# Triangle product: operand buffers of 4 channels instead of 8, and attention's semaphores given back

**Profiler page.** How to read it: one execution, slowest core, us unless ns; L and a number is a source line. 1 busy time by engine, 2 the same in 40 slices (tenths; PEclk the granted TensorE clock), 3 DMA queues, 4 the chain that set the end, 5 groups by cost and what they waited for, 6 DMA issues and landing times. The chain is left out here.

```text
span 4652.8 us, 121302 instructions
## 1 busy us (share of the span) xinstructions
PE 4122.8 (89%) x35360; PEld 3284.5 (71%) x35360; DVE 3103.8 (67%) x10981; ACT 3231.0 (69%) x6214; POOL 1889.9 (41%) x3120
## 2 busy tenths in 40 slices
PE   6999999999999999997999669999769995799997
PEld 4666666666666666665777569989657784799986
DVE  4555555555555555555999408887979992388888
ACT  4666666666666666665999537667769993477776
POOL 4333333333333333332444204454544440155555
PEclk9999999999999999998999789999989997899999
DMA  4555555555555555554777779999337776799973
GB/s 107 142 144 144 142 142 143 144 145 145 143 142 143 144 145 144 144 142 109 215 227 217 218 281 312 311 310 313 118 114 220 233 248 229 286 319 317 313 251 116
DMA packets 663122, 910.16 MB, mean 196 GB/s; under 512 B 49056, under 2 KB 413088, under 8 KB 658848
## 3 DMA queue, kind: packets, MB, share of 16 engines
q1 hardware_dynamic: 662944, 908.26, 65.3%
HBM read 471.87 MB, written 234.88 MB: 152 GB/s over the span
## 5 line engine op out<-in xcount | busy, mean ns | idle before, releaser
L248 DVE TENSOR_REDUCE at_row_max<-at_bank_s 128x2 f32<-128x512 f32 x1024 | 671.7, 677 | 843.6 <-PE at_bank_s L363 817.3
L312 ACT ACTIVATE at_pT<-at_bank_sT 128x512 f32<-128x512 f32 x1024 | 609.6, 595 | 129.4 <-PE at_bank_sT L375 110.0
L211 POOL TENSOR_TENSOR at_x_bias<-at_x_res,at_proj_bias 128x256 f32<-128x256 f32 x256 | 187.3, 732 | 1024.0 <-DMA at_x_res<-in_x 1016.7
L375 PE MATMUL at_bank_sT<-at_packed 128*128 128x256 f32 x2048 | 480.9, 316 | 0.0
L363 PE MATMUL at_bank_s<-at_packed 96*128 96x256 f32 x2048 | 400.4, 297 | 6.4 <-DMA at_packed<-at_parts 4.6
L216 POOL TENSOR_SCALAR at_xn<-at_x_in,at_mean_var,at_rstd 128x128 f32<-128x128 f32 x512 | 404.4, 799 | 0.5
L375 PEld LDWEIGHTS at_bank_sT<-at_packed 128*128 128x128 f32 x2048 | 310.9, 190 | 106.5 <-issue 106.3
L363 PEld LDWEIGHTS at_bank_s<-at_packed 96*128 96x128 f32 x2048 | 295.6, 190 | 113.3 <-issue 104.8
L324 ACT ACTIVATE at_parts<-at_bank_kq 128x1024 fp32r<-128x1024 f32 x256 | 262.2, 1024 | 128.8 <-PE at_bank_kq L410 128.8
L341 ACT ACTIVATE at_zT<-at_bank_T,at_one_col 128x256 f32<-128x256 f32 x256 | 121.3, 474 | 302.0 <-PE at_bank_T L446 302.0
L706 ACT ACTIVATE pi_xn<-pi_x_in,pi_rstd_shift 128x128 f32<-128x128 f32 x512 | 296.0, 589 | 22.0 <-POOL pi_rstd_shift L620 22.0
(11 more groups left out here) (206 smaller groups left out, 11292.4 us busy)
## 6 DMA issues: line engine op xcount, KB each, us to landing
at_packed<-at_parts SPq DMA_DIRECT2D x1024, 192.0 KB, 3.3
ab<-po_ab_out SPq DMA_DIRECT2D x16, 4096.0 KB, 23.3
to_a_in<-ab SPq DMA_DIRECT2D x128, 512.0 KB, 5.8
to_b_in<-ab SPq DMA_DIRECT2D x128, 512.0 KB, 6.6
ab<-pi_ab_out SPq DMA_DIRECT2D x16, 4096.0 KB, 23.4
ti_a_in<-ab SPq DMA_DIRECT2D x128, 512.0 KB, 5.8
ti_b_in<-ab SPq DMA_DIRECT2D x128, 512.0 KB, 6.7
at_x_in<-in_x SPq DMA_DIRECT2D x256, 128.0 KB, 2.9
```

What stands on the lines that cost most here:

```text
L211: nc.gpsimd.tensor_tensor(x_bias[b][:], x_res[b][:], proj_bias[:].rearrange("p (a c) -> p a c", a=1).to_broadcast([P, QT, D]), ALU.add).th ...
L248: nc.vector.tensor_reduce(row_max[s.buf(0)][:, :, h], bank_s[h % 2][:].rearrange("p (t k) -> p t k", t=QT), AX_X, ALU.max).then_inc(row_ma ...
L312: nc.scalar.activation(pT[s.buf(-1)][pair][:, t, :, :].rearrange("p h q -> p (h q)"), bank_sT[t][:], ACT.Exp, scale=SCALE).then_inc(p_set, 1)
L375: last = nc.tensor.matmul(bank_sT[t][:, i * T:(i + 1) * T], packed[b][:, h, KEYS, t * P:(t + 1) * P], packed[b][:, h, QUERIES, :], start=T ...
```

**Starting point.**

| | before |
|---|---|
| median of three runs | 4658.23 us |
| profiled execution | 4654.56 us, span 4652.8 us |
| TensorE / VectorE / ScalarE busy | 89% / 67% / 69% |
| a transfer of `to_a_in` / `to_b_in`, 512 KB, issue to landing | 5.8 / 6.6 us |
| transfers of `to_b_in` | 128 |
| first and last matmul of the outgoing product | 2665.3 and 3257.3 us |

**Task.**

```python
x = x + attention(layer_norm(x))                 # per row, 4 heads of 32
for idx, outgoing in enumerate((True, False)):
    zn = layer_norm(x, ln_in_w, ln_in_b)
    a = sigmoid(zn @ w_ag + b_ag) * (zn @ w_ap + b_ap)
    b = sigmoid(zn @ w_bg + b_bg) * (zn @ w_bp + b_bp)
    p = einsum('bijc,bkjc->bikc' if outgoing else 'bjic,bjkc->bikc', a, b)
    p = layer_norm(p, ln_out_w, ln_out_b) @ w_z + b_z
    x = x + p * sigmoid(zn @ w_g + b_g)
```

**Change tried.** The product's operands get four buffers each instead of two, of 4 channels instead of 8; the bytes held are the same. A buffer is one bank's operands, is loaded by two transfers that take both tiles t in one, with rows of 2 KB instead of 4 KB, and is reloaded when its own bank is done. There is one load semaphore for each of the four. Attention's semaphores are allocated by hand; after attention there is a barrier, and then they are cleared and freed.

```diff
-            return ctx.enter_context(nc.semaphore("at_" + name))
+            sems.append(nc.alloc_semaphore("at_" + name))
+            return sems[-1]
...
-    QB = CB // CI
-    NB = NCB // QB // 2
+    NB = NCB * CI // CB // 2
...
+    QB = 4 // CI
...
-    ab_v = ab.rearrange("t p h (n q) i c -> n h t p (q i c)", q=QB)
+    ab_v = ab.rearrange("t p h (n q) i c -> n h p t (q i c)", q=QB)
...
-        a_in = [sb(f"a_in{i}", [P, JT, QB, P, CI]) for i in range(2)]
-        b_in = [sb(f"b_in{i}", [P, JT, QB, P, CI]) for i in range(2)]
+        a_in = [sb(f"a_in{i}", [P, JT, QB, P, CI]) for i in range(2 * BH)]
+        b_in = [sb(f"b_in{i}", [P, JT, QB, P, CI]) for i in range(2 * BH)]
...
-                    for t in range(JT):
-                        sp.dma_start(a_in[buf][:, t].rearrange("p q i c -> p (q i c)"), ab_v[block_at, ih, t]).then_inc(ab_loaded[buf], 16)
-                        sp.dma_start(b_in[buf][:, t].rearrange("p q i c -> p (q i c)"), ab_v[block_at + NB, kh, t]).then_inc(ab_loaded[buf], 16)
+                    sp.dma_start(a_in[buf][:].rearrange("p t q i c -> p t (q i c)"), ab_v[block_at, ih]).then_inc(ab_loaded[buf], 16)
+                    sp.dma_start(b_in[buf][:].rearrange("p t q i c -> p t (q i c)"), ab_v[block_at + NB * BH, kh]).then_inc(ab_loaded[buf], 16)
...
-                    if j % 2 == 0 and quarter < QUARTERS and not (last and quarter == QUARTERS - 1):
-
-                        buf = j // 2
-                        sp.wait_ge(p_done, it * (2 * BH) + (quarter * NB + buf + 1) * BH)
-                        if last:
-                            load_ab(quarter + 1, buf, buf)
-                        else:
-                            load_ab(quarter, it * 2 + (buf + 2), buf)
+                    if quarter < QUARTERS and not (last and quarter == QUARTERS - 1):
+
+                        for buf in banks_of(it, j):
+                            sp.wait_ge(p_done, it * (2 * BH) + (quarter * NB * BH + buf + 1))
+                            if last:
+                                load_ab(quarter + 1, buf, buf)
+                            else:
+                                load_ab(quarter, it * (2 * BH) + (buf + 2 * BH), buf)
...
-                    buf, half = j // BH, j % BH
-                    if half == 0:
-                        pe.wait_ge(ab_loaded[buf], (it + (quarter * ITS + 1)) * (2 * JT * 16))
+                    pe.wait_ge(ab_loaded[j], (it + (quarter * ITS + 1)) * (2 * 16))
...
-    attention_layer(nc, x, x_at, at_ln_g, at_ln_b, w_qkv, b_qkv, w_proj, b_proj)
+    attention_sems = attention_layer(nc, x, x_at, at_ln_g, at_ln_b, w_qkv, b_qkv, w_proj, b_proj)
+    nc.all_engine_barrier()
+    nc.clear_and_free_semaphores(attention_sems)
```

More of the change, by code:

```diff
@@ L41, in bank @@
             return ctx.enter_context(nc.psum_tensor("at_" + name, [P, 512], F32))
+        sems = []
         def sem(name):
-            return ctx.enter_context(nc.semaphore("at_" + name))
+            sems.append(nc.alloc_semaphore("at_" + name))
+            return sems[-1]
         ident, one_col = sb("ident", [P, P]), sb("one_col", [P, 1])
@@ L450, in _ @@
                 all_slots(pe, slot)
+        return sems
 def triangle_projections(nc, outgoing, x, ab, tokens, ln_w, ln_b, w_parts, b_parts):
@@ L819, in triangle_product @@
         w_loaded, consts_set, w_gained, w_mm, w_set = (sem(n) for n in ("w_loaded", "consts_set", "w_gained", "w_mm", "w_set"))
-        ab_loaded, y_stored = ([sem(f"{n}{i}") for i in range(2)] for n in ("ab_loaded", "y_stored"))
+        ab_loaded, y_stored = ([sem(f"{n}{i}") for i in range(m)] for n, m in (("ab_loaded", 2 * BH), ("y_stored", 2)))
         x_loaded = [sem(f"x_loaded{i}") for i in range(SLOTS)]
@@ L890, in load_x @@
                     sp.dma_start(x_in[buf][:], x_v[ih, group + kh * EG]).then_inc(x_loaded[buf], 16)
-                load_ab(0, 0, 0)
+                for buf in range(BH):
+                    load_ab(0, buf, buf)
                 for i, (gain, offset, weight, add) in enumerate(((ln_w, ln_b, w_z, b_z), (in_ln_w, in_ln_b, w_g, b_g))):
@@ L897, in _ @@
                     sp.dma_start(bias[:, i, :], add.rearrange("(a c) -> a c", a=1).to_broadcast([P, D])).then_inc(w_loaded, 16)
-                load_ab(0, 1, 1)
+                for buf in range(BH, 2 * BH):
+                    load_ab(0, buf, buf)
                 for buf in range(SLOTS):
@@ L1119, in products @@
                 def products(quarter, it, j):
-                    buf, half = j // BH, j % BH
-                    if half == 0:
-                        pe.wait_ge(ab_loaded[buf], (it + (quarter * ITS + 1)) * (2 * JT * 16))
+                    pe.wait_ge(ab_loaded[j], (it + (quarter * ITS + 1)) * (2 * 16))
                     pe.wait_ge(p_copied, it * (2 * BH) + (quarter * NB * BH + j + 1 - 2 + P_AHEAD))
                     for c in range(4):
-                        pair, one = (half * 4 + c) // CI, (half * 4 + c) % CI
+                        pair, one = c // CI, c % CI
                         for t in range(JT):
-                            last = nc.tensor.matmul(bank_p[j % 2][:, c * P:(c + 1) * P], a_in[buf][:, t, pair, :, one], b_in[buf][:, t, pair, :, one],
+                            last = nc.tensor.matmul(bank_p[j % 2][:, c * P:(c + 1) * P], a_in[j][:, t, pair, :, one], b_in[j][:, t, pair, :, one],
                                                     start=(t == 0), stop=(t == JT - 1))
```

**Estimate beforehand.** The prediction took operand reloads to set the pace in each product's first quarter, with the DMA queue not full. It summed 28 + 12 - 4 = 36 us off 4658, giving 4622 us, between 4592 and 4648.

**Outcome.** The edit saved 1.6% of the run time.

The changed kernel takes 4586.56 us, the median of four runs (4583.35 to 4589.55), against 4661.14 us before, measured beside it: a ratio of 0.9841, 95% interval 0.982 to 0.9861. The profiled execution of after has a span of 4581.5 us, 71.3 less than the 4652.8 of before.

The account below looks back on a forecast made before the run.

Parts of the forecast that it names:

- the place and the mechanism: First quarter of each triangle product: loads set the pace, DMA not full, because 2 MB blocks free only when both banks finish.
- the full rate of the queue: First quarters: rows of 2 KB move 331 GB/s when full, so 33.5 MB take 101 us in place of 115.
- The term: First quarters of the triangle products: a full load queue saves 14 us in each product, 28 in all.
- the middle: Three middle quarters of each product: even 1 MB loads and fewer held-back transfers save 6 us each, 12 in all.
- the barrier: After attention: the extra barrier and clearing of semaphores cost an estimated 4 us, on the path.
- The waits that were named: Middle quarters: SyncE no longer holds back a store and x load; VectorE's 22.1 us of x waits should shrink.
- The way to a slower kernel: Middle slots: 2 KB rows drop the mixed stream from 341 to 302 GB/s, costing 56 us, giving 4690; slower chance 0.05.

**Why the prediction was right about the side and wrong about the size.**

**The main cause.** The kernel got 74.6 us faster because operands are now waited for and reloaded one bank at a time, with three other buffers in flight, so that the load queue stays full in the first quarter of each triangle product, in which nothing but loads, products and evictions runs. The queue went from 289 to 387 GB/s there (from 2680 to 2740 us in both traces), and the two first quarters got 27.9 and 26.1 us shorter, 54 of the 71.3 us between the profiled spans. With the old turn by pairs put back into the changed kernel, and its transfers left as they are, the kernel took 4657.84 us, a ratio of 1.0 to the kernel before (0.999 to 1.0009), at 291 GB/s.

**Right: the place and the mechanism.** The forecast put the gain into the first quarter, where loads set the pace while neither TensorE nor the queue is full, and named the pairwise turn as the cause. It named just one half of that turn, though: that a pair of banks comes free, and is reloaded, only when both are done. With that reload by pairs put back alone the queue still ran at 381 GB/s, and with the wait for pairs alone at 372; the kernel took 4609.3 and 4608.82 us. Only both coarse halves together empty the queue.

**Wrong: the full rate of the queue, the step that made the forecast too small.** The forecast took 331 GB/s as the rate of 2 KB rows at a full queue, by dividing 116 GB/s by a busy share of 0.35 in the last pass, and so 101 us for the quarter's 33.5 MB in place of 115. The full queue moved 387 GB/s, at a share of 1.05: 33.5 MB take 87 us, 28 less than 115, against 27.9 and 26.1 measured. The window that was divided holds stores as well as loads, at a third of the load; the four windows of the operand loads themselves, from 301 GB/s at 0.83 to 279 at 0.73, would have given 363 to 382, or 92 to 88 us. The term was 28 us in both products together and measured 54.

The Trainium skill, "DMA: Bandwidth & Descriptors", section "Where 436 GB/s comes from", says that the HBM side binds for transfers between HBM and SBUF, at about 358 GB/s per core, which is a stack's rate divided by two cores. By that figure the quarter would take an estimated 94 us. The Trainium skill, "DMA: Bandwidth & Descriptors", section "Measured (HBM→SBUF, 128 partitions, SWDGE, issued from GpSimd)", gives that figure as what each core gets with both of them streaming. One core runs here, and its loads went on at 387 GB/s for 60 us: as a bound on a lone core the figure does not agree with this trace, and the measurement decides.

**Left out: the clock of TensorE.** In the long pauses before, the granted clock fell: 0.81 from 2680 to 2740 us, where after the change it was 1.00. The first bank after a pause took 3.9 us in place of 1.9 for the second, which released its pair later and kept the queue empty longer. With the old turn and sixteen extra matmuls in each pause the clock was 1.00 and the queue at 318 GB/s, and from the first product to the first store the quarter took 119.7 and 120.3 us in place of 131.4 and 128.6. So 8 to 12 us of each quarter's loss came by way of the clock at least; how much more is open, since the extra matmuls may hold up the products themselves. It is not what made the sum too small: the 293 GB/s of before that the sum started from were measured at the fallen clock. The Trainium skill, "TensorE: Matmul & The Clock Gate", section "What's actually happening", tells that a gate sets the array's clock by how busy it has lately been, to 1.2 or 2.4 GHz; the trace agrees, with 3.9 us for the bank after a pause and 1.9 for the next.

**Roughly right: the middle; too dear: the barrier.** The forecast gave the three middle quarters, where the work of the quarter before runs beside the products, 12 us in both products together; with the last pass they gave 12.4 and 5.6. How much of this is the change's own is uncertain: with the old turn put back the same stretches took 606.3 and 607.6 us, 3.0 and 5.7 more than after, so that 9 to 18 us is what the runs support. The waits that were named did go: in the middle of the outgoing product SyncE waited 141.0 us for banks before it could go on, and 0.4 us after, and VectorE's waits for x, 31.3 us, are gone. A run with the old turn but the reload of pairs one slot later removed nearly all of the same waits, but made TensorE wait at the ends of quarters and took 4668.33 us, so it does not size them. The barrier with the clearing was put at 4 us without a row to show it; from attention's last store to the next load the two profiles have 2.6 us before and 3.6 after, so that it cost about 1.

**The way to a slower kernel did not come about.** It had rows of 2 KB drop the mixed stream of the middle quarters, loads and stores together, from 341 to 302 GB/s. These quarters ran at 332 GB/s and a share of 0.95 after, against 317 at 0.93 before, and the old turn with 2 KB rows took the time of the old turn with 4 KB rows.

**What to carry to other kernels.**

Where loads set the pace and yet the queue is not full, count the turn of a buffer, from its landing over its use to its reload, against the transfer time of what else is in flight: the same bytes in four buffers instead of two, each waited for and reloaded by itself, took this queue from 289 to 387 GB/s, and four buffers handled by pairs left it at 291. Take the full rate of a queue from a window with the same mix of loads and stores, at as high a busy share as the trace has. And where the granted clock falls in a pause of TensorE, as here, count the pause twice: for its length, and for the slower work behind it that passes the buffer on later.

**What the runs showed of the hardware that was not expected.**

Two tiles' rows of 2 KB in one transfer and one tile's rows of 4 KB took the same time: with the same coarse turn the queue ran at 291 and 289 GB/s and the kernels' times agree within 0.1%. The queue was not full in either, so that this does not compare their full rates. SyncE's busy time for one issue rose a little, from a median of 0.33 us to 0.37 or 0.38. The DMA share goes above 1.00, to 1.05 at 387 GB/s, so that a share near 0.9 is not read as exactly that part of what the queue can do.

Filling TensorE's pauses in part gave nothing: with the turn by pairs and ten extra matmuls in each pause, most of the first pairs after a pause still took 5.5 to 5.7 us, and the kernel 4659.5 us; with sixteen the pair took 3.9 us, and the kernel, at 4649.64 us, still the time of before (ratio 0.9995). And code that no edit touched moved: with either half of the old turn put back, the first operand load of the outgoing product came at 2657.0 and 2657.1 us, with the whole change at 2648.4; some 6 of the 9 us arose in the projection ahead of it, whose code is the same. Differences of a few us between single profiles are read with that in mind.
